# Residual addition of the first chunk moved from VectorE into TensorE's accumulation, with the eviction on ScalarE

### Which function is being tuned?

```python
x = L0_attn_x                                  # (2, 2048, 1024), float32
# block 1, on the layernorm of x, with 4 layers of width D=128 and FF=512:
h = einsum(x_normed, Win) + bin
for each layer:
    y = silu(layernorm(h)); y = sconv(y)       # a scan over the sequence
    h = h + y * scl                            # "mixer"
    y = layernorm(h)
    y = silu(y @ W1.T + b1) @ W2.T + b2        # "mlp"
    h = h + y                                  # <- the addition that the change moves
x = x + layernorm(h) @ Wout.T + bout
# block 2: a dense 1024x1024 matmul with dequantised weights
x = x + layernorm(x) @ (dequant(base_packed) * scales + w_ortho).T
```

### What does the change do?

In the filling slots the W2 bank is started with a float32 matmul of the identity and h (128x128 by 128x512), and the four matmuls of the second product accumulate onto it. ScalarE then writes bank plus b2 into h and frees the bank, right behind the last of its four activations. VectorE's addition is gone from these nine slots; in all others it stays.

```diff
@@ ScalarE, after the four activations of the MLP @@
                         if j in (1, 2) and fr:
                             front_out(fr[0], j - 1)
+                    if filling(n):
+                        b, k = TURN["W2", c]
+                        act.wait_ge(filled[b], k + 1)
+                        nc.scalar.activation(h[:, stream(c), :], bank[b][:, :], ACT.Identity,
+                                             bias=col("b2", layer(c))).then_inc(drained[b], 1)
@@ VectorE @@
-                if filling(n):
-                    add_mlp(c)
                 if mlp_of(n + 1) is not None:
                     stats(1, mlp_of(n + 1))
@@ TensorE @@
                     b, k = TURN["W2", c]
                     claim("W2", c)
+                    if filling(n):
+                        mm(bank[b][:, :], ident[:, :], h[:, stream(c), :], start=True, stop=False)
                     for j in range(FT):
                         drained_of("W1", c, j)
-                        mm(bank[b][:, :], W2T[:, layer(c), j, :], ff[:, j % 2, :], start=(j == 0),
+                        mm(bank[b][:, :], W2T[:, layer(c), j, :], ff[:, j % 2, :], start=(j == 0 and not filling(n)),
```

### What did one profiled run look like?

How to read it: one execution, slowest core, us unless ns; L and a number is a source line. 1 busy time by engine, 2 the same in 40 slices (tenths; PEclk the granted TensorE clock), 3 DMA queues, 4 the chain that set the end, 5 groups by cost and what they waited for, 6 DMA issues and landing times.

```text
span 900.9 us, 11600 instructions
## 1 busy us (share of the span) xinstructions
PE 830.5 (92%) x3826; PEld 633.6 (70%) x3826; DVE 602.7 (67%) x1265; ACT 431.4 (48%) x769; POOL 365.0 (41%) x534
## 2 busy tenths in 40 slices
PE   4677888787999999999999999999999999999998
PEld 4565556555777777777777777777777777788886
DVE  6658998987677676767676766766666665344442
ACT  4655666675454545556454535455444444412111
POOL 4648888555344443444343433332222223112210
PEclk9888898897999999999999999999999999999999
DMA  8222221321021222121122211111111111121221
GB/s 281 78 86 83 80 94 61 105 71 47 24 71 47 70 72 70 71 71 60 35 72 71 70 48 47 48 48 47 47 48 47 47 47 48 47 94 47 94 71 47
DMA packets 18705, 61.07 MB, mean 68 GB/s; under 512 B 1939, under 2 KB 3030, under 8 KB 18646
## 3 DMA queue, kind: packets, MB, share of 16 engines
q1 hardware_dynamic: 18596, 60.32, 19.2%
q10 hardware_dynamic: 50, 0.01, 0.0%
HBM read 43.55 MB, written 16.78 MB: 67 GB/s over the span
## 4 chain that ended last, share of the span: by engine, by line
PE 82%; ACT 7%; DVE 5%; issue 3%; POOL 2%; DMA 0%; ACTq 0%; POOLq 0%; DVEq 0%
PE bank L1109 15%; PE bank L1111 15%; PE bank L1110 14%; PE bank L1252 11%; PE bank L1156 6%; PE bank L1103 6%; PE bank L1096 4%; PE bank L1089 3%; PE bank L1236 3%; PE bank L1237 3%; PE bank L1242 3%; ACT normed L582 3%; POOL rstd L443 1%; DVE z L1030 1%; ACT xT L593 1%
## 5 line engine op out<-in xcount | busy, mean ns | idle before, releaser
L1109 PE MATMUL bank<-w_hi,x_hi 128*128 128x512 f32 x512 | 210.5, 411 | 0.0
L1110 PE MATMUL bank<-w_lo,x_hi 128*128 128x512 f32 x512 | 202.2, 395 | 0.0
L1111 PE MATMUL bank<-w_hi,x_lo 128*128 128x512 f32 x512 | 202.2, 395 | 0.0
L703 ACT ACTIVATE ff<-bank,par 128x512 f32<-128x512 f32 x128 | 84.5, 686 | 176.2 <-PE bank L1242 176.1
L443 POOL TENSOR_TENSOR rstd<-var,minus_half 128x4 f32<-128x4 f32 x72 | 77.8, 1080 | 203.3 <-DVE var L869 203.1
L876 DVE TENSOR_TENSOR xr<-bank,xr 128x512 f32<-128x512 f32 x128 | 86.5, 690 | 93.1 <-PE bank L1111 93.1
L426 POOL TENSOR_TENSOR rstd_w<-var_w,minus_half 128x1 f32<-128x1 f32 x64 | 47.9, 749 | 242.7 <-DVE var_w L856 241.6
L1252 PE MATMUL bank<-ff,W2T 128*128 128x512 f32 x256 | 128.5, 601 | 5.8 <-ACT ff L703 5.8
L582 ACT ACTIVATE normed<-bank,shift,rstd 128x128 f32<-128x128 f32 x288 | 107.7, 469 | 25.3 <-POOL shift L445 25.2
L864 DVE BATCH_NORM_STATS2 bn<-bank 128x6 f32<-128x256 f32 x144 | 54.6, 421 | 88.3 <-PE bank L1089 87.9
L1111 PEld LDWEIGHTS bank<-w_hi,x_lo 128*128 128x128 f32 x512 | 96.1, 188 | 23.9
(11 more groups left out here) (134 smaller groups left out, 1351.8 us busy)
## 6 DMA issues: line engine op xcount, KB each, us to landing
xr<-in_L_attn_x_dram SPq DMA_DIRECT2D x36, 512.0 KB, 4.1
out_dram<-xr SPq DMA_DIRECT2D x32, 512.0 KB, 2.9
xin<-in_L_attn_x_dram SPq DMA_DIRECT2D x26, 512.0 KB, 3.3
xr<-in_L_ffn_w_ortho_dram SPq DMA_DIRECT2D x8, 512.0 KB, 3.3
xr<-n_L_ffn_base_packed_dram SPq DMA_DIRECT2D x8, 256.0 KB, 3.7
xr<-in_L_attn_W_dram SPq DMA_DIRECT2D x1, 1024.0 KB, 5.3
z<-in_L_attn_Win_dram SPq DMA_DIRECT2D x1, 512.0 KB, 8.3
normed<-in_L_attn_Wout_dram SPq DMA_DIRECT2D x1, 512.0 KB, 6.8
```

The costliest lines, as they stand in the source:

```text
L703: nc.scalar.activation(ff[:, j % 2, :], bank[b][:, :], ACT.Silu, bias=col("b1", layer(c) * FT + j)).then_inc(drained[b], 1)
L1109: mm(ps, hi, w_h, start=first, stop=False)
L1110: mm(ps, hi, w_l, start=False, stop=False)
L1111: return mm(ps, lo, w_h, start=False, stop=last)
```

### How long did it take before?

| what | value |
|---|---|
| time, median of 3 runs | 905.3 us (901.98 to 907.33) |
| the profiled execution's own time | 902.71 us |
| its span | 900.9 us |
| PE busy | 830.5 us (92%) |
| DVE busy | 602.7 us (67%) |
| ACT busy | 431.4 us (48%) |
| POOL busy | 365.0 us (41%) |
| granted TensorE clock, mean | 0.972 of full speed |
| slots 1 to 9, roughly 60 to 222 us: PE, DVE busy from 60 to 204 us | 112.0 and 124.4 of 144 us |

### What was predicted before the run?

The prediction took slots 3, 5, 6, 7 and 8 as TensorE-bound, and 2, 4 and 9 as VectorE-bound. From 905.3 us, 5 x 0.86 = 4.3 us gave 909.6, taken as 909.3 us, range 904.5 to 912.5.

### What happened to the run time?

The edit cost 0.76% of the run time.

| | before | after |
|---|---|---|
| time, median | 905.21 us (901.98 to 907.69, 6 runs) | 911.94 us (910.24 to 914.37, 6 runs) |
| ratio after / before | | 1.0076, 95% interval 1.005 to 1.0102 |
| profiled execution: its own time, span | 902.71, 900.9 us | 910.24, 908.4 us |
| DVE busy | 602.7 us | 596.6 us |
| ACT busy | 431.4 us | 435.8 us |

The kernel became 6.7 us slower by the medians, and 0.76% by the ratio, which is 6.9 us. VectorE lost its nine additions, and that bought nothing.

What follows compares the result with a forecast made beforehand.

Steps and rivals of the forecast that it cites:

- likeliest case: For the whole kernel's time: within 0.5% of the time before, chance 0.53.
- VectorE's addition never sets the end: In slots 1 to 9, VectorE loses a 0.75 us addition that never sets the end; no gain counted.
- One float32 matmul costs 0.86 us: On TensorE ahead of the second product, where TensorE doesn't wait in slot 7: 0.86 us, moving everything behind it.
- Five TensorE-bound slots: In slots 3, 5, 6, 7 and 8 the chain goes through TensorE: 5 x 0.86 = 4.3 us.
- the VectorE-bound ones: In slots 2, 4 and 9 the chain comes down VectorE's mixer; the added matmul was taken to fit into idle time.
- neighbour: A VectorE-bound neighbour may absorb a little of the added time, so 909.3 us was taken where the sum is 909.6.
- ScalarE's eviction costs little: ScalarE's eviction lies behind transposes of 0.87 and 0.45 us, before anybody needs h, so it costs little.
- The clock could pay it back: Slots 3, 5, 7: clock kept high returns up to 0.84 us each on transposes, as much on first product; about 905 us.

### Why the prediction held in its range and missed in its likeliest case

A slot is one step of the list that every engine walks through; the change acts in slots 1 to 9. The main cause of the slowdown is the identity matmul on TensorE. Added alone to the kernel before it cost 0.46%, 4.2 us of the 6.9 us (0.76%) of the change. The rest goes with ScalarE's eviction (the write of the bank into h) standing ahead of other ScalarE work: with the matmul (and with it the residual) taken out and the eviction left in its place the kernel was 0.31% slower than before (0.13% to 0.49%), and with the eviction moved behind the final normalisation too it was not slower at all (ratio 0.9998, 95% interval 0.9978 to 1.0018).

- **VectorE's addition never sets the end, so taking it off gains nothing.** Borne out. Between 60 and 222 us no addition of the MLP's result stands in the chain of waits of the kernel before. The kernel without the additions, without the matmul and with the late eviction took 903.52 us, where before took 904.47 us beside it, with an interval from 0.2% faster to 0.2% slower. The times alone can't tell no gain from a small one that ScalarE's evictions ate.
- **One float32 matmul costs 0.86 us where TensorE doesn't wait.** Right in price: it stands in the chain with 0.86 us, and slots 5, 6 and, with the matmul alone, 8 grew by 0.84 to 0.88 us. The profile shows it as two instructions of 594 ns on average, but they overlap, and its price is the 0.86 us of the chain.
- **Five TensorE-bound slots (3, 5, 6, 7 and 8) give 4.3 us; in the VectorE-bound ones (2, 4 and 9) it fits into idle time.** The sum agrees with the 4.2 us measured, the list does not, so the agreement is in part luck. With the matmul alone the traces show 5.99 us over slots 2 to 8, and 0.77 us returned behind them by the clock. Slot 2 was VectorE-bound and grew by 0.79 us (0.58 us with the matmul alone), since the chain there turned to TensorE; the idle time was smaller than the matmul, and the prediction had not read it. Slot 4 grew by 2.21 us, 0.80 us of it in the same way and 1.41 us by an input projection of 3.14 instead of 1.73 us at the lower clock. In slot 9 it did fit: from slot 8's end to the middle's normalisation (the layernorm of x ahead of block 2) are 20.55 us before and 20.54 us with the matmul alone. No neighbour absorbed anything; none of slots 2 to 8 became shorter.
- **ScalarE's eviction costs little, as it comes before anybody needs h.** This is the step that failed. The prediction asked who needs h; it didn't ask what stands behind the eviction in ScalarE's queue. In slot 8 the eviction waited 1.22 us for the second product, and the final normalisation started behind it at 205.12 us. TensorE needs the bank that this normalisation frees, and its idle time of 1.39 us appears in the trace. With the eviction moved, slot 8 shrank by 1.57 us. In slot 9 the same order holds up the middle's normalisation: from slot 8's end to its start are 21.25 us in the changed kernel, 20.54 us with the matmul alone and 20.70 us with the eviction moved. The two make 2.3 us in the traces. By the times the move was worth 0.33% without the matmul (1.0031 to 0.9998, give or take 0.27%) and 0.12% with it (1.0076 to 1.0064), which isn't resolved.
- **The clock could pay it back, up to 0.84 us on the transposes in each of slots 3, 5 and 7 and as much again on the first product.** In part it did, in the traces. In slot 7, which grew by 0.03 us alone, the eight transposes took 1.21 us instead of 1.71 and the matmul behind them 0.86 instead of 1.20; slot 3 got back 0.38 us, slot 5 nothing. The shifted work did not keep the clock up: at the start of slot 7's work it was 0.50 of full speed in both kernels, and it rose earlier relative to the work. Slot 4 lost 1.41 us to it, so no net gain is shown.

The two lines of the kernel before in slot 7, of which the second ran in part at the higher clock:

```profile
175.14 1.71 PE bank L1103 x8
176.85 1.20 PE bank L1252 x2
```

The Trainium skill, "TensorE: Matmul & The Clock Gate", Part 1, states that the gate knows two levels, 1.2 and 2.4 GHz, and that the same kernel shows different numbers of matmuls at the lower one from run to run. The trace agrees with the first: the stretch from 124 to 125 us after has a granted clock of 0.50, that from 121 to 122 us one of 1.00. For the second, no two executions of one kernel were traced here, but the mean granted clock of the kernel before ran from 0.966 to 0.975 over 18 executions.

What lifted the time above the forecast was ScalarE's share, which the sum had put at nothing: 909.3 us was forecast, 911.94 us came, within 904.5 to 912.5 but beyond the half per cent that was held likeliest.

### What carries over to other kernels?

Work taken off an engine is worth only what it stood for on the chain; here nine VectorE additions of 0.75 us were worth nothing, while their replacement, 0.86 us of TensorE each, cost 0.46%. When an instruction is put into an in-order queue, look at what follows it there and at who waits for that, and not at its own consumer alone: an eviction that waits 1.22 us for its input holds back the normalisation behind it, and with that a bank. And read the slack of a slot bound by another engine before calling an addition free in it; it may be smaller than the addition.

### What did the runs show of the hardware?

A longer TensorE stage can cost more than its own length in one execution. Doubling the identity matmul made slots 2 to 8 longer by a further 11.03 us in the trace, where the second copies in them are 7 x 0.86 = 6.0 us long (by the medians the doubling cost 9.2 us, from 6.0 to 12.4 with the intervals). The trace puts the surplus on stretches at half of the full clock that now fall on other work: eight input-projection matmuls take 1.73 us at the higher clock and 2.63 to 3.40 us where the stretch reaches them. Before such a stretch TensorE is idle: in the kernel before, it was busy for 0.00 us between 101 and 103 us, and the granted clock was 1.00 in the first of these microseconds, 0.66 in the second and 0.50 in the two behind them, in the later of which the work came. The windows of the kernel before (us, busy times, granted clock, DMA share, GB/s):

```profile
101.00:102.00 1.00, 0.00 (x0) 0.00 (x0) 0.96 (x5) 0.00 (x0) 0.95 (x1) 1.00 0.99 397
102.00:103.00 1.00, 0.00 (x0) 0.00 (x0) 0.96 (x2) 0.66 (x2) 0.97 (x2) 0.66 0.32 123
103.00:104.00 1.00, 0.01 (x1) 0.04 (x1) 1.00 (x3) 1.00 (x4) 0.92 (x3) 0.50 0.00 0
104.00:105.00 1.00, 1.00 (x4) 0.67 (x4) 1.00 (x3) 1.00 (x4) 1.00 (x1) 0.50 0.00 0
```
